# Three split tiles a unit instead of two, with low parts written in place and two factors in PSUM

## What was changed

One tile more of each unit may be split (`SPLIT_FROM` 2 to 1), and the split columns of all units grow. The low part now overwrites the product itself (`low` is the same memory as `prods`, seen as fp32r), so `prods` is three whole units and `prod_lo` is gone; a product now waits for the split part of three units before. GpSimd no longer does a part of (0,0) but the first 3.5 banks of the low parts of (1,0) and (1,3), after a ScalarE cast of those banks alone. The products of (0,0) and (1,1) read their factor from PSUM (`near`), where ScalarE copies `base` and `hid[1]` in turn; layer 0's product is one instruction. The loads, the opening of block 0 and the place of some ScalarE work are adapted.

```diff
-SPLIT_FROM = 2
-SPLIT_COLS = {(0, 0): 3 * BANK, (1, 0): 4 * BANK, (1, 1): 4 * BANK, (1, 2): 4 * BANK, (1, 3): 7 * BANK // 2}
+SPLIT_FROM = 1
+NS = NT - SPLIT_FROM
+SPLIT_COLS = {(0, 0): 4 * BANK, (1, 0): 5 * BANK, (1, 1): 9 * BANK // 2, (1, 2): 9 * BANK // 2, (1, 3): 5 * BANK}
+
+FAR_COLS = {(1, 0): 7 * BANK // 2, (1, 3): 7 * BANK // 2}
+NEAR = (1, 1)
...
+def is_far(c, x):
+    return x in FAR_COLS and c + (x == (1, NHT - 1)) < NB - 1
...
-        prods = sb("prods", [P, SPLIT_TILES + SRING * (NT - SPLIT_FROM), N])
...
-        prod_lo = [sb(f"prod_lo{u}", [P, (NT - SPLIT_FROM) * N], f32r) for u in range(RING)]
+        prods = sb("prods", [P, SRING * NT, N])
+        low = nc.alloc_sbuf_tensor_at("low", [P, SRING * NT, N], f32r, offset=prods_at)
+        prod = [prods[:, NT * u:NT * (u + 1), :] for u in range(SRING)]
...
+        prod_hi = [sb(f"prod_hi{u}", [P, NS * N], f32r) for u in range(RING)]
...
-        far_prod = spare[:, :, :].rearrange("p h n -> p (h n)")
+        near = spare[:, :, :].rearrange("p h n -> p (h n)").rearrange("p (t n) -> p t n", t=1)
... GpSimd
-            def low0(k, slot, sslot):
-                pool.wait_ge(hi0_ready, k + 1)
-                nc.gpsimd.tensor_tensor(prod_lo[slot][:, N:N + BANK], split_prod[sslot][:, 1, 0:BANK],
-                                        prod_hi[slot][:, N:N + BANK].bitcast(fp32),
-                                        ALU.subtract).then_inc(lo0_ready, 1)
+            def far_low(k, slot, sslot, x):
+                c = slice(0, FAR_COLS[x])
+                pool.wait_ge(far_hi_ready, fars(k, x))
+                nc.gpsimd.tensor_tensor(low_prod[sslot][:, c], split_prod[sslot][:, c],
+                                        prod_hi[slot][:, c].bitcast(fp32), ALU.subtract).then_inc(far_lo_ready, 1)
...
             def step(c, j):
-                if c + 1 < NB:
-                    low0(at(c + 1, j), *slots(c, L0_POS))
+                if c > 0 and is_far(c - 1, (1, NHT - 1)):
+                    far_low(at(c, j) - 1, *slots(c - 1, US - 1), (1, NHT - 1))
+                if is_far(c, (1, 0)):
+                    far_low(at(c, j), *slots(c, 1), (1, 0))
                 if c + 4 < NB:
                     gather(c + 4, j)
... VectorE
             def room(index):
-                wait(dve, whole_used, index - RING + 1)
-                wait(dve, lo_ready, index - SRING + 1)
+                wait(dve, prod_used, index - SRING + 1)
...
+            def product(sslot, factor, tiles):
+                nc.vector.tensor_tensor(prod[sslot], tiles[:, :, :], factor.to_broadcast([P, NT, N]),
                                         ALU.mult).then_inc(prod_ready, 1)
...
-            def layer0_product(index, slot, sslot, c, j):
+            def layer0_product(sslot, c, j):
...
+                dve.wait_ge(near_ready, 2 * k - 1)
...
+                product(sslot, near, rot[r])
+            def low_part(index, slot, sslot, x, far):
+                c = slice(FAR_COLS[x] if far else 0, SPLIT_COLS[x])
                 dve.wait_ge(hi_ready, index + 1)
...
+                nc.vector.tensor_tensor(low_prod[sslot][:, c], split_prod[sslot][:, c],
                                         prod_hi[slot][:, c].bitcast(fp32), ALU.subtract).then_inc(lo_ready, 1)
... TensorE
-            def split_part(x, index, slot, sslot, acc, block_of0=None):
+            def split_part(x, index, slot, sslot, acc, far_count=None, last=True):
...
                 pe.wait_ge(lo_ready, index + 1)
-                if x[0] == 0:
-                    pe.wait_ge(lo0_ready, block_of0 + 1)
+                if far_count is not None:
+                    pe.wait_ge(far_lo_ready, far_count)
... ScalarE
+            def high_part(index, slot, sslot, x, far=False):
                 act.wait_ge(prod_ready, index + 1)
                 wait(act, prod_used, index - RING + 1)
...
+                first = FAR_COLS[x] if far else 0
+                if far:
+                    nc.scalar.copy(prod_hi[slot][:, 0:first], split_prod[sslot][:, 0:first]).then_inc(far_hi_ready, 1)
+                c = slice(first, SPLIT_COLS[x])
+                nc.scalar.copy(prod_hi[slot][:, c], split_prod[sslot][:, c]).then_inc(hi_ready, 1)
...
+            def copy_base(k):
+                act.wait_ge(base_loaded, (k + 1) * 16)
+                wait(act, prod_ready, unit_index(k - 2, NEAR_POS) + 1)
+                nc.scalar.copy(near[:, 0, :], base[:, 0, :]).then_inc(near_ready, 1)
+            def copy_hid(k, b, nth):
+                h = NEAR[1]
+                act.wait_ge(hid_loaded[b][h], nth * HID_DMAS[h] * 16)
+                act.wait_ge(prod_ready, unit_index(k, L0_POS) + 1)
+                nc.scalar.copy(near[:, 0, :], hid[b][:, h, :]).then_inc(near_ready, 1)
```

More of the change, by code:

```diff
@@ L49 @@
 TOP1_AT, TOP2_AT = 2, 3
-SPLIT_FROM = 2
-SPLIT_COLS = {(0, 0): 3 * BANK, (1, 0): 4 * BANK, (1, 1): 4 * BANK, (1, 2): 4 * BANK, (1, 3): 7 * BANK // 2}
+NEAR_POS = FULL_STEP.index((1, 1))
+COPY_BASE_AT = NEAR_POS
+COPY_HID_AT = L0_POS
+SPLIT_FROM = 1
[3 more added lines that the diff above has]
+NEAR = (1, 1)
 def split_tiles(layer):
@@ L76, in nth_of, with fars @@
     return c // ring + 1 if j is None else j * (BODY // ring) + (c // ring + 1)
+def is_far(c, x):
+    return x in FAR_COLS and c + (x == (1, NHT - 1)) < NB - 1
+def fars(k, x):
+    return 2 * k + (1 if x == (1, 0) else 2)
 def slots(c, pos):
@@ L116, in build_tower @@
         hid = [sb(f"hid{b}", [P, NHT, N]) for b in range(2)]
-        SPLIT_TILES = RING * SPLIT_FROM
-        prods = sb("prods", [P, SPLIT_TILES + SRING * (NT - SPLIT_FROM), N])
[L120 to L123, removed]
-        prod_lo = [sb(f"prod_lo{u}", [P, (NT - SPLIT_FROM) * N], f32r) for u in range(RING)]
+        prods_at = nc.sbuf_base
+        prods = sb("prods", [P, SRING * NT, N])
+        low = nc.alloc_sbuf_tensor_at("low", [P, SRING * NT, N], f32r, offset=prods_at)
+        prod = [prods[:, NT * u:NT * (u + 1), :] for u in range(SRING)]
+        split_prod = [prods[:, NT * u + SPLIT_FROM:NT * (u + 1), :].rearrange("p t n -> p (t n)") for u in range(SRING)]
+        low_prod = [low[:, NT * u + SPLIT_FROM:NT * (u + 1), :].rearrange("p t n -> p (t n)") for u in range(SRING)]
+        prod_hi = [sb(f"prod_hi{u}", [P, NS * N], f32r) for u in range(RING)]
         turn_a = [sb(f"turn_a{b}", [P, CN]) for b in range(2)]
@@ L138, in build_tower @@
         w0_sb = sb("w0_sb", [P, NT, O])
+        w1_at = nc.sbuf_base
+        w1_sb = sb("w1_sb", [P, NHT, NT, O])
+        w1_low = nc.alloc_sbuf_tensor_at("w1_low", [P, NHT, NT, O], f32r, offset=w1_at)
         half_sb = sb("half_sb", [P, 1])
-        w1_sb = sb("w1_sb", [P, NHT, NT, O])
         w0_hi = sb("w0_hi", [P, 1, split_tiles(0), O], f32r)
@@ L143, in build_tower @@
         w1_hi = sb("w1_hi", [P, NHT, split_tiles(1), O], f32r)
-        w1_lo = sb("w1_lo", [P, NHT, split_tiles(1), O], f32r)
+        w1_last_lo = sb("w1_last_lo", [P, NHT, O], f32r)
         w_turn = sb("w_turn", [4 * HALFTURN, O])
@@ L191, in build_tower @@
         base_loaded = sem("base_loaded")
+        near_ready = sem("near_ready")
+        first_loaded = sem("first_loaded")
         head_loaded = [sem(f"head_loaded{b}") for b in range(ROTS)]
@@ L205, in build_tower @@
         lo_ready = sem("lo_ready")
-        hi0_ready = sem("hi0_ready")
-        lo0_ready = sem("lo0_ready")
+        far_hi_ready = sem("far_hi_ready")
+        far_lo_ready = sem("far_lo_ready")
         prod_used = sem("prod_used")
@@ L243, in wait, with layer0_acc @@
                 eng.wait_ge(s, value)
+        def layer0_acc(c):
+            return out1[1] if c == 0 else out0
         def work_out(eng, *values):
@@ L273, in load_turn, with load_rot @@
                              xs[k, HALFTURN:F, :].rearrange("m (c n) -> (m c) n", n=CN)).then_inc(turn_loaded[b], 16)
-            def load_rot(k, r, t, loaded):
+            def load_rot(k, r, t, done):
                 first = xs[k, R * t:F, :]
                 src = bass.AP(tensor=first.tensor, offset=first.offset, ap=[[N, F], [N, R], [1, N]])
-                sp.dma_start(rot[r][:, t, :], src).then_inc(loaded[r], 16)
+                sp.dma_start(rot[r][:, t, :], src).then_inc(done, 16)
             def load_base(c, j):
                 k, b, nth = at(c, j), c % 2, nth_of(c, j, 2)
-                done = 1 if j is None and c == 1 else unit_index(k - 2, L0_POS) + 1
-                work_out(sp, done, nth * 32)
-                wait(sp, prod_ready, done)
+                work_out(sp, 2 * k - 3, nth * 32)
+                if j is None and c == 1:
+                    sp.wait_ge(prod_ready, 1)
+                elif not (j is None and c == 0):
+                    sp.wait_ge(near_ready, 2 * k - 3)
                 sp.wait_ge(store_done[b], nth * 32)
@@ L296, in load_rots @@
                 sp.wait_ge(store_done[b], nth * 32)
[L297 to L300, removed]
+                for t in range(NT):
+                    load_rot(k, r, t, (head_loaded, tail_loaded)[t // 2][r])
```

(130 more changed lines are left out.)

29 lines of the change are left out of this document (3 added, 26 removed).

## The program it belongs to

```python
def _cin_layer(h, x0, W, b):          # h: (B, H, 64), x0: (B, 32, 64)
    z = einsum('bhd,bmd->bhmd', h, x0).reshape(B, H * 32, 64)
    return relu(einsum('bcd,oc->bod', z, W) + b[None, :, None])
out0 = _cin_layer(e, e, W0, b0)               # 128 channels
direct1 = _cin_layer(out0[:, :64], e, W1, b1) # 128 channels
z = sum over the last axis of concatenate([out0[:, 64:], direct1])
h = relu(concatenate([z, dense_ctx]) @ W_top1 + b_top1)
y = relu(h @ W_top2 + b_top2) @ W_top3
```

## Where the time went without the edit

| | before |
|---|---|
| time, median of 3 | 2124.14 us (2123.9 to 2127.14) |
| the profiled execution's own time | 2123.47 us |
| its span | 2121.7 us, granted TensorE clock 0.997 |
| TensorE matmul busy | 2081.0 us, 98% |
| VectorE busy | 2048.3 us, 97% |
| ScalarE busy | 1357.7 us, 64% |
| GpSimd busy | 1168.1 us, 55% |
| from 1000 to 1500 us: TensorE, VectorE busy | 500.00 us, 500.00 us |
| chain that ended last | TensorE 98% of the span |

### Profiler output for the unedited kernel

The page is one execution under the profiler, slowest core; times in us unless marked ns, Lnnn a source line. Parts: engine busy times, 40 slices in busy tenths (PEclk is TensorE's granted clock), DMA queues, the critical chain, the costliest instruction groups (busy, mean ns, idle before and its releaser), DMA issues.

```text
span 2121.7 us, 24999 instructions
## 1 busy us (share of the span) xinstructions
PE 2081.0 (98%) x6664; PEld 1240.8 (58%) x6664; DVE 2048.3 (97%) x908; ACT 1357.7 (64%) x4753; POOL 1168.1 (55%) x389
## 2 busy tenths in 40 slices
PE   2999999999999999999999999999999999999999
PEld 1566566566566566566556556556556556665654
DVE  3999999999999999999999999999999999999992
ACT  2567666667666666666666666666667667667664
POOL 4555755655655745745754755655655745755210
PEclk8999999999999999999999999999999999999999
DMA  6787677677677677677677677676676676676640
GB/s 191 188 198 166 167 187 160 166 188 156 169 188 154 170 188 156 169 187 156 170 188 155 169 190 151 172 190 149 174 189 149 173 190 150 172 192 150 162 93 1
DMA packets 165076, 351.80 MB, mean 166 GB/s; under 512 B 24737, under 2 KB 86433, under 8 KB 164866
## 3 DMA queue, kind: packets, MB, share of 16 engines
q1 hardware_dynamic: 156802, 342.61, 68.1%
q0 software_dynamic: 8192, 8.40, 1.5%
HBM read 187.34 MB, written 12.59 MB: 94 GB/s over the span
## 4 chain that ended last, share of the span: by engine, by line
PE 98%; DMA 1%; ACT 0%; SPq 0%; DVE 0%; POOL 0%; issue 0%; POOLq 0%
PE out L565 95%; PE out L629 1%; PE out L676 1%; DMA rot<-xs 0%; DMA stack<-turn_lo 0%; ACT out L746 0%; PE out L665 0%; PE out L679 0%; PE out L658 0%; PE spare L665 0%; PE spare L658 0%; POOL gathered L402 0%; DMA gathered<-table,idx_now 0%; DMA row_of_field<-field_row 0%; DMA xs<-gathered 0%
## 5 line engine op out<-in xcount | busy, mean ns | idle before, releaser
L565 PE MATMUL out<-prods,w_sb 128*128 128x512 f32 (+1 forms) x2816 | 1240.0, 585 | 24.0 <-DVE prods L473 23.9
L463 DVE TENSOR_TENSOR prods<-rot,hid 128x4096 f32<-128x4096 f32 x256 | 1133.3, 4427 | 8.3 <-DMA hid<-act 8.3
L565 PEld LDWEIGHTS out<-prods,w_sb 128*128 128x128 f32 x2816 | 530.5, 190 | 583.9 <-issue 547.9
L722 ACT CAST prod_hi<-prods 128x2048 fp32r<-128x2048 f32 (+1 forms) x256 | 472.7, 1846 | 600.6 <-PE out L565 595.7
L402 POOL DMA_INDIRECT gathered<-table,idx_now x256 | 778.7, 3042 | 69.0 <-issue 68.7
L410 POOL TENSOR_TENSOR prod_lo<-prods,prod_hi 128x512 fp32r<-128x512 f32 x64 | 372.9, 5827 | 781.7 <-ACT prod_hi L718 781.7
L489 DVE TENSOR_TENSOR prod_lo<-prods,prod_hi 128x2048 fp32r<-128x2048 f32 (+1 forms) x256 | 569.8, 2226 | 0.0
L565 PE MATMUL out<-prod_hi,w_hi 128*128 128x512 f32 (+1 forms) x1216 | 495.0, 484 | 0.0
L565 PE MATMUL out<-prod_lo,w_hi 128*128 128x512 f32 (+1 forms) x1216 | 380.8, 390 | 0.0
L565 PE MATMUL out<-prod_hi,w_lo 128*128 128x512 f32 (+1 forms) x1216 | 379.7, 389 | 0.0
L565 PEld LDWEIGHTS out<-prod_hi,w_hi 128*128 128x128 f32 x1216 | 225.4, 189 | 136.3 <-issue 106.9
(11 more groups left out here) (46 smaller groups left out, 367.8 us busy)
## 6 DMA issues: line engine op xcount, KB each, us to landing
rot<-xs SPq DMA_DIRECT2D x256, 512.0 KB, 6.4
hid<-act SPq DMA_DIRECT2D x128, 512.0 KB, 7.9
hid<-act SPq DMA_DIRECT2D x256, 256.0 KB, 7.7
base<-xs SPq DMA_DIRECT2D x64, 512.0 KB, 6.6
xs<-gathered SPq DMA_DIRECT2D x64, 128.0 KB, 6.1
stack<-turn_hi SPq DMA_DIRECT2D x128, 64.0 KB, 2.5
stack<-turn_lo SPq DMA_DIRECT2D x128, 64.0 KB, 2.5
gathered<-table,idx_now POOLq DMA_INDIRECT x256, 6.3
```

The source lines that it names most:

```text
L463: nc.vector.tensor_tensor(out_ap, tiles[:, :, :].rearrange("p (a t) n -> p a t n", a=2), factor.to_broadcast([P, NT, N]).rearrange("p (a t ...
L565: return nc.tensor.matmul(acc[:, at_col:at_col + z.shape[-1]], w, z, start=start, stop=stop)
L722: nc.scalar.copy(prod_hi[slot][:, c], split_prod[sslot].rearrange("p t n -> p (t n)")[:, c]).then_inc(hi_ready, 1)
```

## On the chip

The kernel needs nearly the same time, 0.5% more.

| | before | after |
|---|---|---|
| time, median of 5 | 2123.9 us | 2135.17 us (2133.03 to 2136.54) |
| ratio, 95% interval | | 1.005 (1.0039 to 1.0061) |
| span of the profiled execution | 2121.7 us | 2134.3 us |
| usual length of a block | 31.89 us | 31.88 us |
| blocks longer than that | 3 of 61, 0.8 us in all | 8 of 61, 12.0 us in all |

A forecast was written before the change was run, and what follows sets the result against it. TensorE and VectorE were taken as both full; the smaller saving, 0.7 us a block over 64 blocks, is 45 us, giving about 2079 us. Adding 16 us of new waiting gave 2095 us, between 2073 and 2130.

The forecast's parts named there:

- Both engines full, 0.7 us less TensorE work a block: In the body, TensorE and VectorE busy throughout; 4.5 more split banks, each 0.16 us cheaper, save TensorE 0.7 us a block.
- VectorE 0.9 us less, and nothing extra for a factor in PSUM: On VectorE, fewer low-part columns (8,960 to 8,192) and two instructions fewer save about 0.9 us a block; PSUM source costs nothing.
- 1792 columns take about 4 us on GpSimd, start after a cast of 1.69 us that waits for the same release as the product, and VectorE waits if they run over: GpSimd's low parts, after ScalarE's copy, need nearly a whole 4.33 us product; an overrun delays VectorE's next subtraction.
- 0.1 to 0.5 us lost a block, 0.25 likely: New waiting at GpSimd's hand-overs to VectorE, set against 0.7 us saved; 0.25 us a block, 16 us in all.
- The two overruns set only against VectorE's spare time: GpSimd's two parts a block, in the slower case, each hold VectorE about 0.5 us more than it has spare.
- The way to the slower side: GpSimd starts so late that a block takes 0.3 us longer than before, about 2143 us; slower given 0.15.

## Review

### Why the prediction was wrong

The forecast was 2095 us and faster; it came out at 2135.17 us, 0.5% slower than before. Main cause: GpSimd's two subtractions of 1792 columns run past the VectorE product beside them and hold VectorE's next subtraction up by 0.4 to 0.5 us each, in a closed loop of hand-overs that is 31.87 us long, against 31.89 us a block before. With most of GpSimd's columns left out the time was 2088.01 us, so 47 us hang on this. That ate the saving; the other 11 us, which make the kernel slower than before, come from the turns of the program's own loop, where the engines jump back after six blocks.

- *Both engines full, 0.7 us less TensorE work a block.* Right. With most of GpSimd's columns left out a block took 31.16 us, 0.73 less than before, and TensorE had no gap in the 40 us looked at.
- *VectorE 0.9 us less, and nothing extra for a factor in PSUM.* Right: the products take 4.41 us with the factor in PSUM or SBUF, and 31.88 less the overruns of 0.9 us leaves 31.0.
- *1792 columns take about 4 us on GpSimd, start after a cast of 1.69 us that waits for the same release as the product, and VectorE waits if they run over.* Right, as a mechanism: 4.06 us, and subtractions of 1.47 and 1.34 us where 0.95 is enough. The figure of 4 us was partly luck, for the row it was read from (1.27 us for 512 columns) scales to 4.4.
- *0.1 to 0.5 us lost a block, 0.25 likely.* This step failed: the loss is 0.72 us (31.88 against 31.16), the whole saving. The estimate named no time for GpSimd's start. It starts 0.92 and 0.79 us after the products beside it, so its 4.06 us run 0.65 and 0.52 us past their 4.33, and VectorE loses 0.52 and 0.39, of which it had 0.2 to spare.
- *The two overruns set only against VectorE's spare time.* This left out that they are tied by the way round: layer 0's product, the whole part of (0,0), the split part of (1,3), ScalarE's cast, GpSimd, the held-up VectorE, layer 0's next product. When VectorE gains at one place it only reaches the other earlier and waits longer there. With two of the four row gathers moved ahead of one of GpSimd's subtractions, one held-up subtraction fell from 1.47 to 0.96 us, the other rose from 1.34 to 1.87, and the block stayed at 31.88. When TensorE let ScalarE's cast start three matmuls earlier, the time fell to 2110.73 us; with both edits it fell to 2103.31 us.
- *Could the way round have been added up from the rows of before?* Only in part. Four whole and five split banks are 6.9 us, the cast 1.7, GpSimd 4.0, three products and three subtractions about 18.8: 31.4 us with no gaps, which still leaves some 0.45 us a block and so about the forecast. The missing 0.4 us is in the hand-overs, 0.3 of it on TensorE, where 7.23 us pass from the whole part of (0,0) to the cast. With 4.4 us for GpSimd the sum is 31.8 us and the saving gone.
- *The way to the slower side: about 0.5 us beyond VectorE's spare time at each of two places, 2143 us.* Close in time, by luck: VectorE's overruns ate the saving and no more; what made the kernel slower was something the prediction did not have.
- *The turns of the program's loop* were left out. Eight blocks, one at each turn, took 0.5 to 3.5 us longer, 12.0 us in all, against 0.8 before. ScalarE idles 4.4 to 5.1 us at the turn before the change and 4.2 to 7.2 after it. Before, the wait of some 5 us that it had ahead of its next cast took this up; in the two turns followed in the trace after the change, a subtraction of VectorE (by 1.32 and 3.82 us) and the cast for GpSimd wait behind it. With a loop body of 18 blocks two long blocks were left and the time was 2130.23 us, so the long blocks belong to the turns. What makes ScalarE idle there was not tried.

That VectorE's subtraction waits for GpSimd to end, and does not just run slower, is seen from its end: GpSimd ends at 1014.76 us, VectorE's 1.47 us end at 1015.58, 0.82 later, nearly its undisturbed length. The 1.34 us end 0.82 us after GpSimd too, and so do the 1.87 us with the gathers moved. The Trainium skill, in "SBUF — State Buffer", section "Who interferes with whom", says that a VectorE instruction with two SBUF inputs contends with a GpSimd instruction that reads SBUF, and that the order of issue decides which one blocks; this trace agrees, as GpSimd had started 3.4 us before VectorE (1010.70 against 1014.11 us) and VectorE waited.

### What to carry to other kernels

Where two engines exclude each other, a part that fits its window on paper (4.06 us in 4.33) fits only if it starts with the window: find what releases its start, and add up the closed way round, hand-overs included, before trusting the savings on single engines. A saving that leaves that loop as long as it is (the gathers' order: 0 us alone, 7 us once the loop was cut) shows nothing until the loop is shorter. When slack is used up, look at what it had been hiding, such as an engine's idle time where the program jumps back.

### What the runs showed of the hardware

- A GpSimd copy of 4 elements took 0.18 us beside a PSUM-fed product and 14.92 us when it came just after one: five back-to-back VectorE instructions with two SBUF inputs kept it out, though they have boundaries between them, and it ended 0.14 us after the next PSUM-fed product had started. Half a bank less for GpSimd (three banks instead of three and a half) let that happen, and the time rose to 2305.29 us.
- The wait for the other engine shows up as length, not as idle time: in the changed kernel VectorE shows no gap in a block that holds 0.9 us of waiting, and each held-up subtraction looked at ends 0.82 us after GpSimd's. Comparing equal shapes by their shortest length finds it.
